# Second FFN phase: expert rows scattered to their tokens' places and read back in runs, instead of gathered

**Trace summary.** One profiled execution on the slowest core, in us unless ns is written; L12 is line 12 of the kernel. 1 busy time (PEld: TensorE's weight loads), 2 busy tenths in 40 slices (PEclk: granted clock), 3 DMA queues, 4 the chain that ended last, 5 costly groups with the idle time before them and its releaser, 6 DMA issues. The chain is left out here.

```text
span 2371.2 us, 49029 instructions
## 1 busy us (share of the span) xinstructions
PE 2056.5 (87%) x16104; PEld 1440.3 (61%) x16104; DVE 1517.5 (64%) x4212; ACT 1417.9 (60%) x2771; POOL 1163.2 (49%) x1525
## 2 busy tenths in 40 slices
PE   4777899849999999999999999999999777799850
PEld 3555677626666666666666666666665555667640
DVE  7775556636767767776766666666664766555641
ACT  3655566626666666666667666666774555566540
POOL 0776004446665656555654545455531277400676
PEclk9878999958999999999999999999999888999985
DMA  5355878668887888888878888888882114677862
GB/s 133 128 195 205 243 238 260 215 175 235 237 234 231 242 224 247 241 236 230 250 222 233 247 244 241 229 239 244 240 240 78 32 51 161 193 242 242 269 202 75
DMA packets 293456, 493.53 MB, mean 208 GB/s; under 512 B 42452, under 2 KB 196948, under 8 KB 293204
## 3 DMA queue, kind: packets, MB, share of 16 engines
q1 hardware_dynamic: 237364, 309.26, 46.8%
q0 software_dynamic: 53248, 180.01, 23.5%
q10 hardware_dynamic: 2592, 1.13, 0.2%
HBM read 252.56 MB, written 210.89 MB: 195 GB/s over the span
## 5 line engine op out<-in xcount | busy, mean ns | idle before, releaser
L1422 DVE CUSTOM_DVE_ANT_0 at_junk<-at_ps_s,at_rel 128x512 bf16<-128x512 f32 x1024 | 664.5, 686 | 238.0 <-PE at_ps_s L978 209.6
L1153 ACT ACTIVATE at_probs<-at_ps_t 128x512 f32<-128x512 f32 x1024 | 558.0, 598 | 94.1 <-PE at_ps_t L963 81.5
L1162 ACT COPY at_src<-at_ps_r 128x512 f32<-128x512 f32 x512 | 302.1, 590 | 360.9 <-PE at_ps_r L992 258.0
L963 PE MATMUL at_ps_t<-tab_ident,at_rel 128*128 128x128 f32 x3328 | 483.8, 285 | 0.0
L963 PEld LDWEIGHTS at_ps_t<-tab_ident,at_rel 128*128 128x128 f32 x3328 | 361.2, 143 | 69.3 <-issue 2.0
L509 POOL DMA_INDIRECT rows_x<-ffn_xe,rows_index x256 | 263.7, 1030 | 180.7 <-ACT ffn_xe L461 103.1
L519 POOL DMA_INDIRECT ffn_zg<-rows_z,rows_home x176 | 177.0, 1006 | 349.4 <-issue 349.4
L720 DVE TENSOR_TENSOR ffn_h<-ffn_silu,ffn_ps_gate 128x512 f32<-128x512 f32 x248 | 170.5, 687 | 259.7 <-ACT ffn_silu L482 259.1
L1006 PE MATMUL at_ps_v<-at_probs,at_v 128*32 128x256 f32 x4096 | 330.6, 395 | 0.2 <-ACT at_probs L1153 0.2
L978 PE MATMUL at_ps_s<-at_ks,at_qs 31*128 31x512 f32 x1024 | 307.6, 504 | 3.9 <-DVE at_mx L1422 2.3
L482 ACT ACTIVATE ffn_silu<-ffn_ps_mid 128x512 f32<-128x512 f32 x248 | 148.8, 600 | 243.9 <-PE ffn_ps_gate L321 243.4
(11 more groups left out here) (204 smaller groups left out, 3438.1 us busy)
## 6 DMA issues: line engine op xcount, KB each, us to landing
at_band<-at_src POOLq DMA_DIRECT2D x192, 574.0 KB, 4.9
at_rel<-at_band SPq DMA_DIRECT2D x512, 143.5 KB
ffn_w_expert<-rows_w SPq DMA_DIRECT2D x92, 768.0 KB, 5.1
at_band<-at_src POOLq DMA_DIRECT2D x64, 512.0 KB, 5.1
ffn_xg<-rows_x SPq DMA_DIRECT2D x92, 256.0 KB, 3.9
rows_z<-ffn_y SPq DMA_DIRECT2D x92, 256.0 KB, 5.4
rows_x<-ffn_zero SPq DMA_DIRECT2D x46, 256.0 KB, 3.2
at_rel<-at_band SPq DMA_DIRECT2D x64, 128.0 KB
```

Of the source, the lines that this page charges most:

```text
L963: ins = pe.matmul(ps_t[:, i, HALF * n + P * l:HALF * n + P * (l + 1)], rel[:, c % RREL, l, 2 * hp + i, kb * P:(kb + 1) * P], ident[:], sta ...
L1153: act.activation(probs[:, kp, 2 * hp + i].rearrange("p n q -> p (n q)"), ps_t[:, i, :], ACT.Exp).then_inc(exp_done.sem, 1)
L1162: act.copy(src[:, l, 2 * hp:2 * hp + 2, 0:BAND], ps_r[:, :, 0:BAND]).then_inc(qr_out.sem, 1)
L1422: dve.tensor_tensor_reduce(out=junk[:, i, :], in0=ps_s[:, i, :], in1=rel[:, c % RREL, l, h, :], scale=1.0, scalar=-3e38, op0=ALU.add, op1= ...
```

**Starting point.**

| | us |
|---|---|
| median of 3 runs | 2360.72 |
| the profiled execution's own time | 2373.01 |
| span of the profile | 2371.2 |
| busy PE / DVE / ACT / POOL | 2056.5 / 1517.5 / 1417.9 / 1163.2 |

**Task.**

```python
x = x + 0.5 * ffn(layernorm(x), ...)
x = x + attention(layernorm(x), ...)
x = x + 0.5 * ffn(layernorm(x), ...)

def ffn(x, router, ...):                       # x: 8192 x 128
    scores = x @ router                        # 8 experts
    topv, topi = jax.lax.top_k(scores, 2)
    gates = sigmoid(scores at topi, -inf elsewhere).T
    routed = x[None] * gates[:, :, None]
    mid, sw = routed @ w_in[e], routed @ w_swiglu[e]        # per expert, F = 256
    out = (silu(mid) * sw) @ w_out[e]
    shared = (silu(x @ w_in_shared.T) * (x @ w_swiglu_shared.T)) @ w_out_shared.T
    return shared + sum over experts of out
```

**Patch.** In both phases a row of the sorted buffer gets one number more (129 float32 instead of 128): the place of its token and choice, 0 to 16383, which ScalarE copies in beside the scaled row. Cleared rows carry a number from 16384 on. In the second phase VectorE takes the numbers of a job's rows from what was loaded, moves the spare ones apart by job (modulo 8) and makes integers of them; GpSimd scatters the job's rows by them (4 scatters of 128 rows of 512 bytes) into rows_t, and the SP queue no longer stores the rows. A tile is then read back by two plain DMAs of 256 KB, issued by SP, tiles 0 to 9 added at jobs 50 to 59, one a job, and tiles 10 to 15 after the last job. The steps of the map that computed the gathers' numbers are left out in the second phase. The first phase still stores and gathers. New constants "ids" hold the numbers.

```diff
--- before.py
+++ after.py
@@ -77,7 +77,9 @@
     FIRST_B = (NA, NA + TILES[0])
     LAG = 3
     RH = 6
-    RN, RG, RW, RX, RZ = 6, 3, 4, len(rows.sent), len(rows.z_in)
+    RN, RG, RW, RX, RZ, RI = 6, 3, 4, len(rows.sent), len(rows.z_in), 8
+    TOKENS = NA * W
+    MAP_STEPS = 14 if first else 11
     RAW = 8
     PIECES = 3 * E
     MIXED = T * (2 * E)
@@ -122,10 +124,12 @@
         eps, warm = sb("eps", [P, 1]), sb("warm", [P, 1])
         moments = sb("moments", [P, 7, NA * T, 1])
         mean, var = moments[:, 2], moments[:, 6]
-        zero = sb("zero", [P, T, D])
+        zero = sb("zero", [P, T, D + 1])
+        ids = sb("ids", [P, NA + 1, 2, T])
         xn = sb("xn", [P, RN, T, D])
-        xe = sb("xe", [P, RX, 2, T, D])
-        xg = sb("xg", [P, RG, T, D])
+        xe = sb("xe", [P, RX, 2, T, D + 1])
+        xg = sb("xg", [P, RG, T, D + 1])
+        row_ids, beside = sb("row_ids", [P, RI, T, 1], U32), sb("beside", [P, RI, T])
         xT_hi, xT_lo = sb("xT_hi", [P, 2, W], F32R), sb("xT_lo", [P, 2, W], F32R)
         silu, h = sb("silu", [P, RH, W]), sb("h", [P, RH, W])
         h_hi, h_lo = sb("h_hi", [P, RH, W], F32R), sb("h_lo", [P, RH, W], F32R)
@@ -175,7 +179,8 @@
             signal(x) for x in ("mid_done", "silu_done", "h_done", "hhi_done", "hlo_done", "out_done"))
         oT_done, out_turned, added, y_done = (signal(x) for x in ("oT_done", "out_turned", "added", "y_done"))
         z_out = [signal(f"z_out{k}") for k in range(2)]
-        z_in = rows.z_in
+        z_in = rows.z_in if first else [signal(f"z_back{k}") for k in range(RZ)]
+        ids_step, ids_done = signal("ids_step"), signal("ids_done")
         z_step, z_added, stored = signal("z_step"), signal("z_added"), rows.stored
 
         block = phase.enter_context(nc.Block())
@@ -191,6 +196,9 @@
 
         def gathered_at(n):
 
+            if not first:
+                t = n - FIRST_B[1] - 7
+                return t if n < JOBS and GROUPS[0][0] <= t < GROUPS[0][1] else None
             t = (n - FIRST_B[1] - 7) // 2
             return t if n < JOBS and (n - FIRST_B[1] - 7) % 2 == 0 and GROUPS[0][0] <= t < GROUPS[0][1] else None
 
@@ -204,8 +212,11 @@
 
         def got_by(t):
 
-            earlier = 0 if first else len(range(t % RZ, EARLY_TILES, RZ))
-            return 16 * 2 * T * (earlier + t // RZ + 1)
+            return 16 * 2 * (T if first else 1) * (t // RZ + 1)
+
+        def z_written(n):
+
+            return 16 * (1 if first else T) * (b_of(n) // 2 + 1)
 
         def rows_loads(n):
 
@@ -216,13 +227,13 @@
             def constants_in():
 
                 for to, name in ((ranks, "ranks"), (order32, "order"), (bases, "bases"), (steps, "steps"), (upto, "upto"),
-                                 (places, "places"), (starts, "starts")):
+                                 (places, "places"), (starts, "starts"), (ids, "ids")):
                     sp.dma_start(to[:], io[name]).then_inc(const_in, 16)
 
             def clear_spare():
 
                 if first:
-                    sp.wait_ge(consts, 1)
+                    sp.wait_ge(consts, 4)
                     for g in range(2):
                         for s in range(E - 1):
                             at = E * CAPS[g] + s * W
@@ -245,6 +256,8 @@
                 which_e = sp.value_load(which_i[0:1, g, m:m + 1], min_val=0, max_val=E)
                 if b_of(n) >= RG:
                     sp.wait_ge(turned, n - RG + 1)
+                    if not first:
+                        sp.wait_ge(ids_done, b_of(n - RG) + 1)
                 sp.dma_start(xg[:, n % RG], rows.x[g][bass.ds(at, W)].rearrange("(p c) d -> p c d", p=P)).then_inc(rows_in[n % RG], 16)
                 if b_of(n) >= RW:
                     sp.wait_ge(out_done, 2 * (n - RW) + 2)
@@ -258,6 +271,17 @@
                 g, m = group_of(n), n - FIRST_B[group_of(n)]
                 sp.wait_ge(y_done, b_of(n) + 1)
                 sp.dma_start(rows.z[g][m * W:(m + 1) * W].rearrange("(p c) d -> p c d", p=P), y[:, n % 2]).then_inc(z_out[n % 2], 16)
+
+            def load_back(t):
+
+                last = FIRST_B[0 if t < CUT else 1] + TILES[0 if t < CUT else 1] - 1
+                for n in (last - 1, last):
+                    sp.wait_ge(z_out[n % 2], z_written(n))
+                if t >= RZ:
+                    sp.wait_ge(z_added, t - RZ + 1)
+                for k in range(2):
+                    at = k * TOKENS + t * W
+                    sp.dma_start(zg[:, t % RZ, k], rows.t[at:at + W].rearrange("(p c) d -> p c d", p=P)).then_inc(z_in[t % RZ], 16)
 
             def store_result(t):
 
@@ -302,13 +326,19 @@
                     clear_after(1, n - NA - 5)
                 if NA <= n + 2 < JOBS:
                     load_expert(n + 2)
-                if NA <= n - 4 < JOBS:
+                if first and NA <= n - 4 < JOBS:
                     store_rows(n - 4)
+                if not first and gathered_at(n + 1) is not None:
+                    load_back(gathered_at(n + 1))
                 if store is not None and gathered_at(n - 1) is not None:
                     store_result(gathered_at(n - 1))
             if store is not None:
-                for t in LATE:
+                for t in LATE[:RZ]:
+                    load_back(t)
+                for i, t in enumerate(LATE):
                     store_result(t)
+                    if i + RZ < len(LATE):
+                        load_back(LATE[i + RZ])
                 sp.wait_ge(stored, 16 * NA)
             if first:
                 sp.wait_ge(shared_in, 16)
@@ -331,7 +361,7 @@
                 if n >= 1:
                     pe.wait_ge(xlo_done, n)
                 for t in range(T):
-                    ins = pe.transpose(ps_x[:, t * P:(t + 1) * P], src[:, t, :], ident[:])
+                    ins = pe.transpose(ps_x[:, t * P:(t + 1) * P], src[:, t, 0:D], ident[:])
                 ins.then_inc(turned, 1)
 
             def score(n):
@@ -350,7 +380,7 @@
             def rank(q):
                 pe.wait_ge(chain, 12 * q + 12)
                 if q == 0:
-                    pe.wait_ge(consts, 4)
+                    pe.wait_ge(consts, 5)
                 pe.wait_ge(scored, min(2 * q + 3, NA))
                 sel = chosen[:, q % 2]
                 pe.matmul(ps_route[:, 0:ALL * E], order[:, 0, :], sel.rearrange("p t e -> p (t e)"), start=True, stop=False,
@@ -448,7 +478,7 @@
             def rows_out(m):
                 act.wait_ge(out_turned, m + 1)
                 if b_of(m) >= 2:
-                    act.wait_ge(z_out[m % 2], 16 * (b_of(m) // 2))
+                    act.wait_ge(z_out[m % 2], z_written(m - 2))
                 act.copy(y[:, m % 2].rearrange("p t d -> p (t d)"), ps_back[:]).then_inc(y_done, 1)
 
             def scale(t, k):
@@ -457,8 +487,11 @@
                     act.wait_ge(gate_done, q + 1)
                     if t >= RX:
                         act.wait_ge(sent[t % RX], sent_by(t - RX))
+                    if t == 0:
+                        act.wait_ge(const_in, 16 * 8)
+                    act.copy(xe[:, t % RX, :, :, D:D + 1].rearrange("p k s a -> p k (s a)"), ids[:, t])
                 for s in range(T):
-                    ins = act.activation(xe[:, t % RX, k, s, :], xn[:, t % RN, s, :], ACT.Copy,
+                    ins = act.activation(xe[:, t % RX, k, s, 0:D], xn[:, t % RN, s, :], ACT.Copy,
                                          scale=gate[:, q % 2, k, t % PAIR * T + s, :])
                 ins.then_inc(scaled, 1)
 
@@ -519,14 +552,25 @@
                         pool.indirect_dma_start(zg[:, t % RZ, k, s, :], None, rows.z[g],
                                                 bass.IndirectOffsetOnAxis(home[:, q, k, t % PAIR * T + s, :], 0)).then_inc(z_in[t % RZ], 16)
 
+            def scatter_out(n):
+                pool.wait_ge(y_done, b_of(n) + 1)
+                pool.wait_ge(ids_done, b_of(n) + 1)
+                for c in range(T):
+                    pool.indirect_dma_start(rows.t, bass.IndirectOffsetOnAxis(row_ids[:, n % RI, c, :], 0),
+                                            y[:, n % 2, c, :], None).then_inc(z_out[n % 2], 16)
+
             for t in range(NA):
                 scatter(t)
-            for g, (lo, hi) in enumerate(GROUPS):
-                last = FIRST_B[g] + TILES[g] - 1
-                for n in (last - 1, last):
-                    pool.wait_ge(z_out[n % 2], 16 * (b_of(n) // 2 + 1))
-                for t in range(lo, min(hi, HERE)):
-                    gather(t)
+            if first:
+                for g, (lo, hi) in enumerate(GROUPS):
+                    last = FIRST_B[g] + TILES[g] - 1
+                    for n in (last - 1, last):
+                        pool.wait_ge(z_out[n % 2], z_written(n))
+                    for t in range(lo, min(hi, HERE)):
+                        gather(t)
+            else:
+                for n in range(NA, JOBS):
+                    scatter_out(n)
 
         @block.vector
         def _(dve):
@@ -544,6 +588,17 @@
```

(28 more changed lines are left out.)

**After the run.** New time over old: 0.9834, so faster.

The kernel after takes 2321.11 us (median of 4 runs, 2317.85 to 2329.40) against 2361.48 us before: a ratio of 0.9834, 95% interval 0.9809 to 0.9858, 40 us less. On another chip it took 2322.98 us against 2357.57 us, ratio 0.9844 (0.9806 to 0.9881).

The account below looks back on a forecast made before the run. TensorE was taken to bound the second phase's jobs and GpSimd alone, by its gathers, the time after them. The terms summed as 2360.7 - 49 - 8 - 2 + 5 = 2307 us, range 2292 to 2328.

Parts of the forecast that it names:

- The tail: End of second phase: four last-job scatters and plain reads of six tiles, about 31 us, replace 80 us; 49 saved.
- Scatters of earlier jobs hide behind a job of 11 us: Second-phase jobs: scatters need 5 us of GpSimd, free there, per job of 11 us, so they hide.
- A second gain of 8 us from stores that no longer queue behind weight loads: Second-phase jobs: most of ScalarE's 11.4 us wait before y goes, with part of TensorE's loss; 8 us saved.
- 2 us from the shorter map: Shorter map of homes in the second phase: 2 us saved.
- 5 us for the small ScalarE copies: Both phases: a small ScalarE copy per tile adds perhaps 0.2 us to 32 tiles; 5 us lost.
- The strongest way to the other side: Routing stage: 516-byte rows make 256 scatters 0.3 us dearer, adding 77 us, time about 2384; slower overall had chance 0.05.

Follow-up runs that it names:

- tail alone: Kernel before with only the gathers of second-phase tiles 9 to 15 replaced by plain reads in job order: 2316.49 us against 2372.93 us, ratio 0.9773.

**Why the prediction came out as it did.**

The change takes 40 us off (2361.48 to 2321.11 us, ratio 0.9834), where 54 were forecast; 2321 lies in the range of 2292 to 2328, although one step of the prediction failed. The main cause is the end of the kernel: before, 56 gathers of 128 rows stood after the last job's store, one every 1.25 us from GpSimd, with the other engines nearly idle. With those seven tiles read in runs instead, by plain DMAs, and nothing else changed (so that the rows came in job order and not at their tokens' places), the kernel took 56 us less (ratio 0.9773, interval 0.9739 to 0.9807). That is more than the whole change brings. The placing of the rows, which the rest of the change is for, costs some 14 us in the second phase, and 0 to 15 us in the first.

- **The tail: right, with some luck in the size.** The prediction replaced 80 us, from the last copy into y (the buffers of a job's result rows) to the end, by 31. In the profile after, the last copy is done at 2288.4 us and the span ends at 2317.2: 28.8 us, so 51 us saved where 49 were forecast. Two terms were off, in opposite directions. To the landing of the last scatter it took 9.5 us, not 7.5, as GpSimd still had scatters of the job before to send; the reads, additions and stores of six tiles took 19.3 us, not 24. And the term held only because the last copies had been made to wait for GpSimd: with four y buffers they didn't wait, and 38 us passed from the last copy to the end. The Trainium skill, in "DMA: Bandwidth & Descriptors", section "Anatomy of one DMA — SWDGE (gpsimd) path", gives such a DMA a fixed cost of about 2 us that is mostly the receipt of the last write; the trace agrees in the total, with 2.22 us from the last scatter to its landing; no run here shows the receipt by itself.

- **"Scatters of earlier jobs hide behind a job of 11 us": wrong at both ends of the stage.** This is the step that failed. A job takes 5.5 us, read off the copies into y, one a job; 11 us is two jobs. Four scatters take 4 x 1.27 = 5.08 us, so in the middle of the stage they do hide (from job 25 to job 45 it takes 110.4 us, against 111.0 before), but GpSimd is nearly full and has little room to work off a backlog. It enters the jobs with one: the routing scatters hold it until 2038 us, while the first job's rows lie in y at 2026.5. With two y buffers the third job's copy waited 8.61 us, and the jobs ran 6 to 7 us later than before the change from there on. At the end jobs follow one another in 2 to 3 us, faster than 5.08, and the last two copies waited 3.2 and 4.0 us. Together the last copy into y came 11.4 us later than before. With four y buffers these waits went, the last copy came at 436.9 us of the phase instead of 452.5, and the second phase took 475.5 us instead of 481.9. The other scatter cost remained: GpSimd sent the last one 17 us after that copy. With a plain store in place of the scatters (the placing by token left out) the phase took 470.0 us.

- **A second gain of 8 us from stores that no longer queue behind weight loads: not there.** The waits of 0.1 to 1.8 us for the late stores did go in the middle of the stage, but the buffer that a job now waits for is freed by GpSimd instead, and those waits sum to 17.4 us instead of 11.4. With four buffers, where they sum to 3.2 us, the jobs from the first copy into y to the last took 5.3 us less than before, so most of the 8 us was there to be had.

- **2 us from the shorter map (the steps that work out where each token's rows lie): not seen.** The routing stage, in which scaled rows are scattered to their experts, is paced by its scatters; it sent the last of them 201.0 us after the phase's start before and 201.7 after.

- **5 us for the small ScalarE copies: neither shown nor excluded.** Each took 0.20 us, as forecast, and 32 of them make 6.5 us of ScalarE's time (0.2 x 32 is 6.4, not 5). In the second phase the routing stage is only 0.7 us longer. In the first phase the cost of these copies and of the longer rows together varies: the last copy into y was at 471.4 us before and 471.5 in the first profile after, but 8.6 us apart (467.6 and 476.2) in a pair on one chip, and 12 to 15 us apart (469.8 against 482.2 and 485.0) on another. No run separates the two.

- **The strongest way to the other side**, 0.3 us more for each scatter of 516 bytes, didn't happen at GpSimd: 1015 ns against 1014. A cost appeared at the DMA engines instead: between 60 and 240 us of the profile a packet of eight such rows took 199 to 210 ns, one of eight rows of 512 bytes 184 to 185 ns. In the second phase's routing stage the DMA engines of the kernel after were busy only 0.05 to 0.15 of the time up to 1960 us, which fits with the cost staying small there. The Trainium skill, in "DMA: Bandwidth & Descriptors", section "How a descriptor splits into AXI transactions", says that a descriptor that doesn't start on a 256-byte boundary fetches from the boundary below and pays for the bytes it doesn't use. In a buffer that starts on such a boundary, rows of 516 bytes mostly start off one, and rows of 512 never. The direction of the packet times agrees; no run here varied the alignment at one length.

The sum for the second phase, by its own length: 521.5 - 53.5 (tail alone) = 468.0; + 2.0 for what is left without scatters (the longer rows, the numbers, ten tiles read during the jobs) = 470.0; + 5.5 for scatters with four buffers = 475.5; + 6.4 for two buffers = 481.9. The steps aren't one thing each: the kernel with the plain store has two buffers and SP's late stores, and its jobs run as late at job 45 as in the kernel after (361.6 us), so the 2.0 and the 5.5 hold some of that. Each length is of one profile, and the kernel after itself gave 481.9 and 483.1.

The forecast of 2307 us was 14 us too low: 49 + 8 + 2 - 5 = 54 saved, against 51 - 11.4 = 40. Apart from the tail the prediction had 8 + 2 - 5 = 5 us gained, and 11.4 were lost at the last copy into y. Of these 16.4 us, the queue at GpSimd behind two buffers is 15.7, by the run with four (452.5 against 436.9).

**What to carry to other kernels.**

Indirect DMAs that stand alone behind the last job cost their number times the issue interval (here 1.25 us for 128 rows of 512 bytes). Moving them into the jobs pays, but only as far as the issuing engine keeps up: count its time per job against the job's own length, taken from successive instances of one instruction per job, not from pieces of a chain. An engine at 5.08 of 5.53 us hardly recovers from a backlog (with four buffers 13.3 us came down to 9.1 and stayed there), so look at what it still has to do when the jobs begin, at the shortest jobs at the end, and at how many buffers lie between.

**What the runs showed of the hardware.**

- A row longer by 4 bytes left GpSimd's issue time as it was (1015 against 1014 ns) and came with packets of eight rows that were 7 to 14% dearer at the DMA engines (199 to 210 ns against 184 to 185) and SP's packets of four rows 16 to 32% dearer (107 to 119 ns against 90 to 92), between 60 and 240 us of all seven profiles.
- A scatter of 128 rows held GpSimd for 0.97 us as a rule. With four y buffers one of each four took 1.3 to 1.4 us from job 27 to job 50, and the four together 5.5 us instead of 5.08; the cause is not shown.
- A tile read back at every job, beside job loads, raised the DMA share to 1.04, as the profile counts it, and the rate to 356 GB/s for 40 us, and TensorE still was busy 36.15 of 40 us, more than the 34.44 of the kernel before with gathers at 285 GB/s.
- With nothing changed in a phase, its time differed by more than the runs of one chip suggest: the kernel before took medians of 2361.48, 2372.93 and 2357.57 us on three occasions. The length of one phase in the profile was steadier (481.9 and 483.1 us for the second phase of the kernel after in two profiles, and 485.8 with short rows in the first phase and 14 more clearing DMAs in the second), and told differences of 6 us apart that the whole times didn't.
